# Two bias additions of a fused two-layer transformer kernel, moved between TensorE and GpSimd

## The edit

The row of ones, its bias tile `bias16`, the preparation of that tile on VectorE (`split_bias`) and its semaphore go. GpSimd adds `bo` to the input tile `x_in` instead, one unit ahead, behind VectorE's `output` of the turn. The addition of the last bias moves from turn u + 4, right behind ScalarE's normalization, to turn u + 5, behind the VectorE multiplication that opens `h_start`, after which VectorE looks for the maxima of blocks. `first_product` now starts its accumulation in each tile by itself.

```diff
-        e.memset(bias16[:, :], 0.0).then_inc(s_set, 1)
...
+        def biased(x, n, done):
+            e.tensor_tensor(x[:, :, :], x[:, :, :], rows[:, n].unsqueeze(1).to_broadcast([P, N, D]),
+                            ALU.add).then_inc(done, 1)
+
+        def first_bias(u):
+            e.wait_ge(s_ldx[u % 2], 48 * (u // 2 + 1))
+            biased(x_in[u % 2], BO, s_pool_x)
+
+        def last_bias(u):
+
+            e.wait_ge(s_act_n4, u + 1)
+            e.wait_ge(s_dve_hid, min(u + 5, UNITS))
+            biased(r4[u % 3], B8, s_pool_r4)
...
-        for i in range(TURNS_A):
-            p, u4 = i % 2, unit(i - 4)
-            e.wait_ge(s_ve_a, i + 1)
-            e.tensor_tensor(rs_a[p][:, :, :], ve_a[p][:, :, :], half[:, :, :], ALU.pow).then_inc(s_rs_a, 1)
-            if u4 is not None:
-                e.wait_ge(s_act_n4, u4 + 1)
-                e.tensor_tensor(r4[u4 % 3][:, :, :], r4[u4 % 3][:, :, :],
-                                rows[:, B8].unsqueeze(1).to_broadcast([P, N, D]), ALU.add).then_inc(s_pool_r4, 1)
+        first_bias(0)
+        for i in range(TURNS):
+            p, u5 = i % 2, unit(i - 5)
+            if i < TURNS_A:
+                e.wait_ge(s_ve_a, i + 1)
+                e.tensor_tensor(rs_a[p][:, :, :], ve_a[p][:, :, :], half[:, :, :], ALU.pow).then_inc(s_rs_a, 1)
+            if u5 is not None:
+                last_bias(u5)
+            if unit(i + 1) is not None:
+                if u5 is not None:
+                    e.wait_ge(s_dve_out, u5 + 1)
+                first_bias(i + 1)
             if i < TURNS_B:
                 e.wait_ge(s_ve_b, i + 1)
                 e.tensor_tensor(rs_b[p][:, :, :], ve_b[p][:, :, :], half[:, :, :], ALU.pow).then_inc(s_rs_b, 1)
 
     def tensor(e):
-        def bias_row(dst):
-            return e.matmul(dst.rearrange("p (n d) -> p n d", n=N), ones16[:, :],
-                            bias16[:, :].unsqueeze(1).to_broadcast([65, N, D]), start=True, stop=False)
...
             e.wait_ge(s_ldx[p], 48 * (u // 2 + 1))
-            bias_row(w_ps)
-            products(w_ps, lambda c, t: att[p][:, c, t * P:t * P + P], lambda c: w.wo[:, c],
-                     range(DC)).then_inc(s_pe_wo, 1)
+            for t in range(N):
+                for c in range(DC):
+                    ins = e.matmul(w_ps[:, t * D:t * D + D], att[p][:, c, t * P:t * P + P], w.wo[:, c],
+                                   start=(c == 0), stop=(c == DC - 1))
+            ins.then_inc(s_pe_wo, 1)
...
         def first_sum(u):
             e.wait_ge(s_pe_wo, u + 1)
+            e.wait_ge(s_pool_x, u + 1)
...
-                if n == 5:
-                    split_bias()
```

More of the change, by code:

```diff
@@ L1373, in feed @@
     tm, half = m.sb("tm3", [P, 2, N]), m.sb("half", [P, 2, N])
[L1374 to L1378, removed]
+    ones16 = m.sb("ones16", [3, P], BF16)
     w8_p = m.sb("w8_p", [P, 3, DC, D], BF16)
@@ L1406, in feed @@
     s_ldx, s_ldm, s_sto = ([m.sem(f"{n}{p}") for p in range(2)] for n in ("ldx", "ldm", "sto"))
-    s_set, s_const, s_dve = m.sem("feed_set"), m.sem("feed_const"), m.sem("feed_dve")
-    s_pool_r4, s_act_q = m.sem("pool_r43"), m.sem("act_q3")
+    s_set, s_dve = m.sem("feed_set"), m.sem("feed_dve")
+    s_pool_x, s_pool_r4, s_act_q = m.sem("pool_x3"), m.sem("pool_r43"), m.sem("act_q3")
     s_ve_a, s_rs_a, s_nb_a = m.sem("dve_ve_a"), m.sem("pool_rs_a"), m.sem("dve_nb_a")
@@ L1471, in gpsimd @@
             e.memset(to_whole[:, n:n + 1], x).then_inc(s_set, 1)
-        e.wait_ge(s_set, 7)
+        e.wait_ge(s_set, 6)
+        def biased(x, n, done):
[8 more added lines that the diff above has]
+            biased(r4[u % 3], B8, s_pool_r4)
         po = w.pool
@@ L1482, in gpsimd @@
         e.memset(half[:, :, :], -0.5).then_inc(s_set, 1)
-        e.wait_ge(s_set, 8)
-        for i in range(TURNS_A):
-            p, u4 = i % 2, unit(i - 4)
-            e.wait_ge(s_ve_a, i + 1)
-            e.tensor_tensor(rs_a[p][:, :, :], ve_a[p][:, :, :], half[:, :, :], ALU.pow).then_inc(s_rs_a, 1)
-            if u4 is not None:
-                e.wait_ge(s_act_n4, u4 + 1)
-                e.tensor_tensor(r4[u4 % 3][:, :, :], r4[u4 % 3][:, :, :],
-                                rows[:, B8].unsqueeze(1).to_broadcast([P, N, D]), ALU.add).then_inc(s_pool_r4, 1)
+        e.wait_ge(s_set, 7)
+        first_bias(0)
[10 more added lines that the diff above has]
+                first_bias(i + 1)
             if i < TURNS_B:
@@ L1511, in first_product @@
             if u == 0:
-                e.wait_ge(s_const, 1)
                 e.wait_ge(*at.ranked)
@@ L1611, in turn @@
                 e.wait_ge(s_act_z, u2)
-                e.matmul(y_ps.rearrange("p (n d) -> p n d", n=N), ones16[0:3, :],
+                e.matmul(y_ps.rearrange("p (n d) -> p n d", n=N), ones16[:, :],
                          mat_row[p][:, :].unsqueeze(1).to_broadcast([3, N, D]), start=True, stop=False)
@@ L1775, in vector @@
         dv = Tally(s_dve)
[L1777 to L1794, removed]
         def stats(x, mv, k, slot):
@@ L1990, in turn @@
                 first_stats(i + 1)
-        return (split_bias, first_sum, first_stats, variances_a, roots_a, variances_b, roots_b, x_start, x_round,
+        return (first_sum, first_stats, variances_a, roots_a, variances_b, roots_b, x_start, x_round,
                 h_start, h_over, h_round, h_scaled, turn)
@@ L2210, in _ @@
                     scale_w8()
-            (split_bias, first_sum, first_stats, variances_a, roots_a, variances_b, roots_b, x_start, x_round,
+            (first_sum, first_stats, variances_a, roots_a, variances_b, roots_b, x_start, x_round,
              h_start, h_over, h_round, h_scaled, turn) = fd.vector(e)
```

## What the kernel has to compute

```python
x = x + tanh(g_xattn[0]) * (concat @ Wo.T + bo)             # concat: pruned attention, 16 heads
x = x + tanh(g_ffn[0]) * fp4_ffn(layernorm(x))              # 256 -> 704 -> 256, blocks of 16 rounded to FP4
x = x + tanh(g_xattn[1]) * layer_norm(att + dec)            # linear attention, att = q @ (k.T v)
x_q, x_scale = per_token_int8(layernorm(x))
x = x + tanh(g_ffn[1]) * (x_q @ w_q.T * x_scale * w_scale.T + bias)
```

## Baseline

| | before |
|---|---|
| median of 3 runs | 1256.59 us (1256.26 to 1258.84) |
| the profiled execution: time, span | 1260.15 us, 1258.4 us |
| PE busy (TensorE) | 1032.9 us, 82% |
| DVE busy (VectorE) | 1036.3 us, 82% |
| ACT busy (ScalarE) | 912.3 us, 72% |
| POOL busy (GpSimd) | 148.3 us, 12% |

### One profiled run, no edit

The page is one execution under the profiler, slowest core; times in us unless marked ns, Lnnn a source line. Parts: engine busy times, 40 slices in busy tenths (PEclk is TensorE's granted clock), DMA queues, the critical chain, the costliest instruction groups (busy, mean ns, idle before and its releaser), DMA issues.

```text
span 1258.4 us, 17946 instructions
## 1 busy us (share of the span) xinstructions
PE 1032.9 (82%) x5736; PEld 495.1 (39%) x5736; DVE 1036.3 (82%) x2055; ACT 912.3 (72%) x2025; POOL 148.3 (12%) x152
## 2 busy tenths in 40 slices
PE   7869999977777767777777777898999999999974
PEld 5535566621111111111111112346667666766652
DVE  5987677788888888888888887347999999999954
ACT  5335566589999999999999996664466556655643
POOL 2161031120000000000000000001211221122121
PEclk9989999989999999999999998898999999999986
DMA  9613344042120222221113201011011111110000
GB/s 300 170 59 110 110 109 160 18 118 44 32 43 19 39 43 44 44 44 31 38 23 74 43 19 52 9 28 40 26 35 51 43 43 34 58 44 17 17 17 34
DMA packets 77889, 71.79 MB, mean 57 GB/s; under 512 B 13738, under 2 KB 71396, under 8 KB 77796
## 3 DMA queue, kind: packets, MB, share of 16 engines
q1 hardware_dynamic: 77796, 70.65, 21.0%
HBM read 42.83 MB, written 27.28 MB: 56 GB/s over the span
## 4 chain that ended last, share of the span: by engine, by line
PE 39%; ACT 36%; DVE 13%; issue 10%; SPq 1%; DMA 1%; POOL 0%; DVEq 0%; ACTq 0%
ACT ea L1301 18%; ACT prob L1315 15%; PE ps_a L1546 11%; PE ps_b L1505 6%; PE ps_c L1505 2%; PE ps_v L1505 2%; DVE nmax L1202 2%; PE ps_v L1174 1%; PE ps_a L1526 1%; PE ps_a L1555 1%; PE ps_c L1648 1%; PE ps_b L1125 1%; PE ps_c L1158 1%; PE ps_b L714 1%; PE ps_b L739 1%
## 5 line engine op out<-in xcount | busy, mean ns | idle before, releaser
L1301 ACT ACTIVATE ea<-ps_a,nmax 128x512 f32<-128x512 f32 x512 | 363.3, 750 | 85.2 <-DVE nmax L1202 85.2
L1202 DVE TENSOR_REDUCE nmax<-ps_a 128x2 f32<-128x1024 f32 x256 | 313.6, 1225 | 53.0 <-PE ps_a L1125 51.6
L1315 ACT ACTIVATE prob<-ps_b 128x1024 f32<-128x1024 f32 x214 | 236.7, 1106 | 0.0
L1125 PE MATMUL ps_b<-q_st,k_st 52*128 52x512 f16 x512 | 106.9, 394 | 136.9 <-ACT prob L1315 127.9
L1125 PEld LDWEIGHTS ps_b<-q_st,k_st 52*128 52x128 f16 x512 | 26.3, 93 | 365.8 <-ACT prob L1315 303.5
L1546 PE MATMUL ps_a<-wgu,xT 128*128 128x352 f32 x512 | 164.8, 467 | 2.6 <-ACT xT L1679 2.4
L1174 PE MATMUL ps_v<-prob,v_in 128*16 128x512 f32 x1024 | 137.0, 607 | 11.6 <-DVE att L1269 11.6
L1158 PE MATMUL ps_c<-ea,rz 128*32 128x512 f32 x1024 | 138.1, 612 | 0.0
L1301 ACT ACTIVATION_READ_ACCUMULATOR ea<-ps_a,nmax 128x1 f32 x512 | 137.0, 268 | 0.0
L1692 ACT ACTIVATE ea<-ps_a 128x352 f32<-128x352 f32 x128 | 59.6, 466 | 75.8 <-PE ps_a L1546 75.8
L1546 PEld LDWEIGHTS ps_a<-wgu,xT 128*128 128x128 f32 x512 | 94.6, 192 | 50.7 <-issue 5.7
(11 more groups left out here) (280 smaller groups left out, 1688.0 us busy)
## 6 DMA issues: line engine op xcount, KB each, us to landing
k_scr<-k_p SPq DMA_DIRECT2D x24, 256.0 KB, 2.8
q_scr<-q_p SPq DMA_DIRECT2D x24, 256.0 KB, 2.7
q_st<-q_scr SPq DMA_DIRECT2D x32, 192.0 KB, 4.6
k_st<-k_scr SPq DMA_DIRECT2D x32, 192.0 KB, 4.9
c_in<-in_ctx SPq DMA_DIRECT2D x8, 512.0 KB, 4.4
x_in<-in_x SPq DMA_DIRECT2D x8, 512.0 KB, 4.5
v_scr<-v_s SPq DMA_DIRECT2D x8, 512.0 KB, 3.2
v_in<-v_scr SPq DMA_DIRECT2D x16, 256.0 KB, 3.2
```

The lines of the kernel that those rows point to most:

```text
L1125: return e.matmul(bank, left[b][o:o + rows, r, t * P:t * P + P], right[b][o:o + rows, r], start=True, stop=True)
L1202: e.tensor_reduce(nmax[u % 2][:, t].rearrange("p (h r) -> p r h", h=2)[:, r], ps_a[:, z % 2 * 2:z % 2 * 2 + 2], AX_X, ALU.max, negate=True ...
L1301: e.activation(ea[c % RING][:, g % 4], ps_a[:, g % 4], ACT.Exp, bias=nmax[u % 2][:, t, n:n + 1], accum_out=tot[u % 2][:, t, n:n + 1]).then ...
L1315: e.activation(dst, ps_b[:, :, :], ACT.Exp).then_inc(s_prob, 1)
```

## Timing with the edit

New time over old: 0.9957, so close to no change.

| | before | after |
|---|---|---|
| median | 1256.59 us (1255.25 to 1258.84, 5 runs) | 1251.84 us (1250.45 to 1252.26, 5 runs) |
| the profiled execution: time, span | 1260.15 us, 1258.4 us | 1251.53 us, 1249.8 us |
| PE busy | 1032.9 us | 1023.0 us |
| DVE busy | 1036.3 us | 1028.4 us |
| POOL busy | 148.3 us | 164.7 us |

The ratio of after to before is 0.9957, with a 95% interval of 0.9942 to 0.9971: 3.6 to 7.3 us less, 4.75 us by the medians. The two profiled executions differ by 8.6 us, nearly twice that; the profiled execution of before was also slower than each of its five timed ones.

A forecast was written before the change was run, and what follows sets the result against it. The prediction took TensorE to set the closing stage's turn, with VectorE close behind. Its sum was 1256.6 - 4.9 (row) - 0.5 (split) + 0.5 (turns 2 to 4) = 1251.7 us, between 1248.0 and 1256.0 us.

The forecast's parts named there:

- The row's term: Closing stage, TensorE: without the row of ones, products start 0.38 us sooner in thirteen turns, 4.9 us less in all.
- turns 2 to 4: Closing stage: nothing holds the first bias back from VectorE's two-input operations there; 0.5 us more in all.
- the 0.5 us for the split of the bias: Attention stage: some eight small VectorE operations that split the bias go; 0.5 us less.
- TensorE sets the full turn, with VectorE close behind: Closing stage, full turn of 24.9 us: TensorE is busy for 24.54 us, VectorE for 23.93 us, so TensorE limits.
- VectorE needs about 0.7 us less in a turn: Closing stage: moving the last bias saves VectorE 0.96 us a turn, the first bias costs about 0.2 us.
- the first bias took back 0.2 us: Closing stage: the added first bias delays the two-input operation after VectorE's statistics by about 0.2 us.
- most of VectorE's gain turns into a wait: Closing stage: TensorE, 0.38 us shorter, stays the limit, so VectorE mostly waits through the about 0.7 us it saves.
- the maxima and the statistics do not contend with GpSimd: Closing stage: a one-input maximum of 1.62 us hides the last bias; the statistics, read from PSUM, run beside the first bias.
- the rival in which they do and the kernel takes 1263 us: GpSimd contention makes VectorE's turn 25.4 us; 13 turns cost 6.5 us: 1263 us. Slower by over 0.2%: chance 0.09.

The follow-up runs named there:

- the edit: The kernel before, with GpSimd making `rs_b` ahead of the last bias in turns 17 to 19; 1256.38 us against 1257.17 us.

## Looking back

### Why the prediction was right in its time, and wrong in most of its terms

The time was forecast at 1251.7 us and measured at 1251.84 us. It was not reached by the sum that was given, and that the total came out is luck. The row's term, 4.9 us, was 2.9 us too large; a gain of 2.5 us in a closing turn was missing; turns 2 to 4, priced at a loss of 0.5 us, gained 0.5 us; and the 0.5 us for the split of the bias did not show. These errors nearly cancelled.

In what follows a turn is one step of the last stage, which takes 16 units through 21 turns of some 24.9 us each when full. The root is `rs_b`, the reciprocal square root that GpSimd makes for a normalization, from its input `ve_b`.

**The main cause of the measured gain is in a closing turn, not in the full turns.** In the third turn from the end GpSimd's program had the last bias ahead of the root. The bias waited for ScalarE, and the root behind it started 2.73 us after the start of its input; with the bias one turn later it starts 0.25 us after it. With only the bias of the last three units moved, and nothing else changed, the distance between the outputs of that turn and the next fell from 13.25 to 10.77 us, by 2.48 us, and the kernel took 1253.98 us against 1255.90 us. With the whole change but the bias of those units put back, the distance was 13.08 us, where the whole change has 10.59 us, and the kernel took 1255.41 us against 1255.90 us. The prediction gave the closing turns no term and did not look at the order of GpSimd there. The Trainium skill's page "PSUM — Partial Sum Buffer", section "Engine vs sequencer instructions", calls the queues of ScalarE, VectorE and GpSimd strict FIFOs, served in the order in which they were filled. By that rule, the trace agrees: `rs_b` started at 1236.30 us, as the add ended, though its input had been under way since 1233.57 us.

**That TensorE sets the full turn, with VectorE close behind: right.** With the last bias moved alone, VectorE's operation beside it fell from 1.64 to 0.69 us, and the full turn stayed at 24.90 us, as VectorE then waited 1.02 us for TensorE's last product.

**That the row of ones costs 13 x 0.38 = 4.9 us: the mechanism held, the size did not.** The full turn fell from 24.90 to 24.76 us, and with a row of ones times zeros put back it was 24.90 us again. So the row cost 0.14 us. The whole stretch of full turns fell from 243.09 to 241.32 us, by 1.77 us; with the last bias alone moved and the row kept it took 243.02 us, so 1.70 us of that hang on the row. Beside the attention, the distance between the first two first sums of the stage was 13.94 us with the row and 13.81 us without it, and the first of them came sooner by as much: 0.26 us for the two. In all that makes 2.0 us. The 0.38 us that the chain of before shows reaches from the start of the row to its modelled end. The next matmul had started 1006.35 - 1006.14 = 0.21 us after the row. And without the row the products take longer: from their first matmul to that of the gate products it was 1008.08 - 1006.35 = 1.73 us before and is 1002.03 - 1000.23 = 1.80 us after, as no row runs ahead of their first weight load to cover it. So the row's own 0.21 us, less the 0.07 us that it hid, make the 0.14 us. That the cover is what makes up the 0.07 us is read from the two timelines and was not tried by itself.

**That VectorE needs about 0.7 us less in a turn: right.** From the start of one output to the end of the next xg it took 1029.99 - 1005.16 = 24.83 us before and 1023.39 - 999.25 = 24.14 us after. Of the 0.95 us won at xg the first bias took back 0.2 us, as forecast, though from another operation: `ve_b`, a one-input operation on SBUF, grew from 0.17 to 0.38 us, and the two-input operation behind it started 0.21 us later, just as GpSimd's add ended, and kept its length.

**That most of VectorE's gain turns into a wait: right.** It is the 0.62 us for the last product. But the gain was not idle either: with the row replaced and the last bias left in its old place, VectorE held TensorE back for 0.45 us a turn, the turn took 25.01 us, and the kernel 1259.61 us against 1257.17 us (from 0.1 us less to 4.4 us more). VectorE's relief is what lets TensorE's 0.14 us count.

**That the maxima and the statistics do not contend with GpSimd, against the rival in which they do and the kernel takes 1263 us: right.** The maximum took 1.62 us before and after, and so did the pair of statistics operations, at 0.75 us. The Trainium skill's page "GPSIMD Engine Reference", section "8. Key points", puts the contention on VectorE instructions with two SBUF inputs or in a 2-port mode. By that rule, the trace agrees: the maximum, with one input, kept its time beside an add of 1.28 us, and the two-input operation on xg grew to 1.64 us beside one. Small one-input TENSOR_SCALARs, 0.17 us alone, took 0.38 us and, in another kernel, 1.12 us; whether they ran in such a mode no run here shows.

**That turns 2 to 4 lose 0.5 us: wrong in its sign.** In turn 4, with no `output` in it yet, the first bias held a tiny VectorE operation back, from 0.16 to 1.22 us, but the term left out that the last bias goes from this turn as well. With the last bias alone moved the turn fell from 24.26 to 23.32 us, with the whole change to 23.74 us: 0.5 us gained in sum, at a granted clock of 1.00 throughout. Here VectorE's relief pays by itself. Turns 2 and 3 together took 59.3 us both before and after, though at clocks that differ.

**That the split of the bias costs 0.5 us: not borne out.** Its eight operations took 2.55 us of VectorE's time, but the first sum behind them waits for TensorE's first product: after, VectorE stood idle for 2.47 us there. The first sum came 0.44 us sooner, at 759.76 instead of 760.20 us, of which the trace of after was ahead by 0.3 us in the attention already. The other 0.13 us are the row's: with the split gone and a row put back, the first sum came as late behind the same operation of the attention as before (11.95 us behind the last clearing of `top`, and 11.82 us without the row).

**The sum as measured:** 2.5 us in the closing turn, 2.0 us for the row with the full turns, 0.5 us in turn 4: 5.0 us, against the 4.75 us of the medians and their interval of 3.6 to 7.3 us. What the places at which TensorE's clock falls add to the difference of the medians, or take from it, was not separated.

### What to carry to other kernels

The busy time that a chain shows for a pipelined matmul is not what its removal gives back: take the distance to the start of the next one, and ask what the matmul had covered. Where two engines are within half a microsecond of each other in a turn, a change that helps one can be worth nothing there alone, and its two halves have to be priced together. The turns at either end have limits of their own and need terms of their own. When work moves on an engine with a fixed order, look at every place where the order changes, the closing turns above all: there no other work fills a wait.

### What the runs showed that was not expected

A tiny operation can be held as long as a large one. With GpSimd's add of 1.28 us beside it, a TENSOR_SCALAR of VectorE on four elements a partition took 1.12 us instead of 0.17 us, in the middle of a serial chain of five such operations. It ended at 1240.47 us, as the add did (1240.45 us). That gave back 0.95 us of the 2.48 us that the edit was to win.

TensorE's granted clock falls to its lower level at places that differ from one execution to the next, and the trace carries that along. Busy us by stretch where the attention ends and the closing stage begins (columns as above, before first, then after):

```profile
765.00:770.00 5.00, 4.54 (x15) 1.42 (x16) 2.88 (x8) 2.96 (x6) 0.00 (x0) 0.53 0.35 111
770.00:775.00 5.00, 4.46 (x19) 2.12 (x18) 0.00 (x0) 2.16 (x6) 0.00 (x0) 0.78 0.00 0
```

```profile
765.00:770.00 5.00, 4.88 (x30) 2.07 (x30) 2.68 (x5) 3.14 (x7) 0.00 (x0) 1.00 0.32 107
770.00:775.00 5.00, 3.08 (x19) 0.61 (x15) 3.30 (x8) 4.24 (x10) 1.02 (x1) 0.92 0.00 0
...
775.00:780.00 5.00, 3.81 (x14) 0.79 (x15) 4.78 (x14) 3.00 (x6) 0.24 (x1) 0.50 0.62 180
```

The granted clock of 0.53 is near the lower level, 1.2 GHz, and 1.00 is the upper one, 2.4 GHz. Before, it fell from 765 us on, after from about 775 us on, behind other work. In that stretch alone the trace of after gained 3.0 us on that of before (from 0.44 us ahead at the first sum of the stage to 3.47 us at the second). No work of the change explains it: with the last bias alone moved, which leaves this stretch as it was, it took 13.94 us at a clock of 1.00, against 16.83 us before, at 0.80, and 13.81 us after. Whether the change moves the places where the clock falls is open. Of the four traces with the split of the bias three show the low clock in this stretch, and of the four without it none does; no run tried that by itself. Near the end the clock worked the other way: from the output of turn 17 to that of turn 18 after took 18.46 us and before 17.52 us, so that of the 2.66 us by which the next distance shrank only 1.70 us are left from the output of turn 15 to the end (78.89 and 77.19 us). So the two profiled executions differ by 8.6 us and the medians by 4.75 us. The argument above therefore rests on turns at a granted clock of 1.00, and in the closing turn, where the clock was lower in both, on the wait of the root, which is the same 2.73 us in three traces and 0.25 us in the five others.
